# VectorE's loop over eight batches: three batches' chains interleaved, and a reciprocal step merged into the quotient

## What was changed

Three edits belong together.
- **Order.** DVE's list is written out anew, so that instructions of lag 0, 1 and 2 alternate in the rounds 0 to 7. In the last two rounds, where lag 0 has ended, a second list with nearly the old order is used (`at_end`). `slot_numbers` is cut in two steps. On PE, `residual_in` and the part of `positions` that needs no one-hot (`slots_so_far`) now stand ahead of `to_channels`.
- **Arithmetic.** `NR` is numerator and denominator times `R0` in one instruction of 512 elements, and `Y = (NR_den - 2)*NR_num`, which is the negated quotient. `DR` and `R` are gone: two instructions where there were three.
- **Sign.** `to_tokens` multiplies by a second constant, minus the identity, which POOL sets up at the start with a memset and an `affine_select`.

```diff
-        def run(stages):
+        def run(stages, at_end=None):
             for n in range(min(lag for lag, _ in stages), B + max(lag for lag, _ in stages)):
-                for lag, stage in stages:
+                for lag, stage in (at_end if at_end and n >= B else stages):
...
+            pool.memset(minus[:, :], 0.0).then_inc(s["minus_set"], 1)
...
+            pool.wait_ge(s["minus_set"], 1)
+            pool.affine_select(out=minus[:, :], in_=minus[:, :], compare_op=ALU.not_equal, fill=-1.0, base=0,
+                               pattern=[[-1, P]], channel_multiplier=1).then_inc(s["minus_set"], 1)
...
-            def newton_product(b, j):
+            def with_reciprocal(b, j):
                 dve.wait_ge(s["r0_ready"], HC * (b + 1))
                 dve.wait_ge(s["nd_done"], HC * (b + 1))
                 if b >= 2:
-                    dve.wait_ge(s["recip_done"], b - 1)
-                dve.scalar_tensor_tensor(out=DR[:, j], in0=ND[:, j, 0], scalar=-1.0, in1=R0[:, j],
-                                         op0=ALU.mult, op1=ALU.mult).then_inc(s["dr_done"], 1)
...
+                dve.tensor_tensor(NR[:, j], ND[:, j], R0[:, j].unsqueeze(1).to_broadcast([P, 2, HC, T]), ALU.mult)\
+                    .then_inc(s["nr_done"], 1)
+
+            def minus_quotient(b, j):
+                dve.wait_ge(s["nr_done"], b + 1)
                 if b >= 2:
                     dve.wait_ge(s["x1_ready"], b - 1)
-                dve.tensor_tensor(Y[:, j], ND[:, j, 1], R[:, j], ALU.mult).then_inc(s["y_ready"], 1)
+                dve.scalar_tensor_tensor(out=Y[:, j], in0=NR[:, j, 0], scalar=-2.0, in1=NR[:, j, 1],
+                                         op0=ALU.add, op1=ALU.mult).then_inc(s["y_ready"], 1)
...
-            run([(0, scan), (0, num_den), (-1, times_v), (0, others_stats), (1, stats), (1, mean_var), (1, variances),
-                 (2, top_logits), (2, top_experts), (2, picks_in_order), (2, one_hot), (2, earlier_picks),
-                 (0, newton_product), (0, newton_step), (0, quotient), (0, others_shift), (2, picked_slots), (2, slot_numbers)])
-
+            run([(0, scan), (0, num_den), (-1, times_v), (0, others_stats), (2, top_logits), (1, stats), (2, top_experts),
+                 (1, mean_var), (2, picks_in_order), (1, variances), (2, one_hot), (0, with_reciprocal), (2, picked_slots),
+                 (0, minus_quotient), (2, slot_sums), (0, others_shift), (2, earlier_picks), (2, slot_numbers)],
+                at_end=[(1, stats), (1, mean_var), (1, variances), (2, top_logits), (2, top_experts), (2, picks_in_order),
+                        (2, one_hot), (2, earlier_picks), (2, picked_slots), (2, slot_sums), (2, slot_numbers)])
...
+            pe.wait_ge(s["minus_set"], 2)
...
-                    last = nc.tensor.matmul(YT[j][:, h * P:(h + 1) * P], Y[:, j, h, :], ident[:, :], start=False,
+                    last = nc.tensor.matmul(YT[j][:, h * P:(h + 1) * P], Y[:, j, h, :], minus[:, :], start=False,
...
-            def positions(b, j):
+            def slots_so_far(b, j):
...
+
+            def positions(b, j):
...
-            run([(-1, to_channels), (0, residual_in), (2, positions), (1, normed_to_channels), (0, to_tokens), (1, logits)])
+            run([(0, residual_in), (2, slots_so_far), (-1, to_channels), (2, positions), (1, normed_to_channels), (0, to_tokens), (1, logits)])
```

More of the change, by code:

```diff
@@ L84, in xattn_moe @@
         ident = sb("ident", [P, P])
+        minus = sb("minus", [P, P])
         tri = sb("tri", [P, P], BF16)
@@ L118, in xattn_moe @@
         R0 = sb("R0", [P, 2, HC, T])
-        DR = sb("DR", [P, 2, HC, T])
-        R = sb("R", [P, 2, HC, T])
+        NR = sb("NR", [P, 2, 2, HC, T])
         Y = sb("Y", [P, 2, HC, T])
@@ L177, in xattn_moe @@
         FY = [bank[4 + j][:, :].rearrange("p (a c) -> p a c", a=2) for j in range(2)]
[L179 removed]
+        names = """colT_ready cols6_done x0_in x1_in v0_in v1_in col_in gw_in sh_in sdn_in zero_set consts ident_set minus_set tri_set
             st1_done mv1_done low_done ln_ve1_done rstd1_done nb1_done decay_e tf_clamped cols_done decay_done gwT_ready gwT_done
[L181 removed]
+            ek_ready ekv_ready xt_ready col0_done scan_done nd_done ln_ready r0_ready nr_done y_ready x1_ready st2_done
             mv2_done ve2_done ln_ve2_done rs2_done nm2_done one_rs2_done nb2_done n_ready base_ready nt_ready hT_ready lg_ready
@@ L476, in first_reciprocal @@
                 if b >= 2:
-                    act.wait_ge(s["y_ready"], b - 1)
+                    act.wait_ge(s["nr_done"], b - 1)
                     act.wait_ge(s["r0_ready"], HC * (b - 1))
@@ L641, in num_den @@
                 if b >= 2:
-                    dve.wait_ge(s["y_ready"], b - 1)
+                    dve.wait_ge(s["nr_done"], b - 1)
                 dve.tensor_tensor(ND[:, j, :, :, 0], XT[j][:, :, :, 0], top[:, :].unsqueeze(1).to_broadcast([P, 2, HC]),
@@ L725, in picked_slots, with slot_sums @@
                                   ALU.mult).then_inc(s["picked_done"], 1)
-            def slot_numbers(b, j):
+            def slot_sums(b, j):
                 dve.wait_ge(s["picked_done"], b + 1)
@@ L730, in slot_numbers @@
                     dve.tensor_reduce(slot_v[:, j, :], picked[:, j], AX.X, ALU.add).then_inc(s["slot_v_done"], 1)
-                    dve.wait_ge(s["slot_v_done"], b + 1)
+            def slot_numbers(b, j):
+                dve.wait_ge(s["slot_v_done"], b + 1)
+                with nc.allow_low_precision("row numbers are whole numbers below 2^15"):
                     dve.scalar_tensor_tensor(out=slot_all[:, b, :], in0=slot_v[:, j, :], scalar=-1.0, in1=slot_v[:, j, :],
                                              op0=ALU.mult, op1=ALU.max).then_inc(s["slot_ready"], 1)
-            run([(0, scan), (0, num_den), (-1, times_v), (0, others_stats), (1, stats), (1, mean_var), (1, variances),
-                 (2, top_logits), (2, top_experts), (2, picks_in_order), (2, one_hot), (2, earlier_picks),
-                 (0, newton_product), (0, newton_step), (0, quotient), (0, others_shift), (2, picked_slots), (2, slot_numbers)])
+            run([(0, scan), (0, num_den), (-1, times_v), (0, others_stats), (2, top_logits), (1, stats), (2, top_experts),
[3 more added lines that the diff above has]
+                        (2, one_hot), (2, earlier_picks), (2, picked_slots), (2, slot_sums), (2, slot_numbers)])
             dve.wait_ge(s["tot_ready"], 1)
```

7 lines of the change are left out of this document (removed).

## The computation

```python
x = x + wkv(time_decay, time_first, layernorm(x), ctx)      # a scan over the tokens
h = rmsnorm(layernorm(x)) * norm_w                          # (8*128, 256)
scores = softmax(h @ gate_w.T);  topk_w, topk_ids = top_k(scores, 4)
# every (token, pick) gets the next free row of its expert's buffer
routed = sum_k topk_w[k] * (silu(row @ w13_gate) * (row @ w13_up)) @ w2   # of expert topk_ids[k]
shared = (silu(h @ shared_gate_w) * (h @ shared_up_w)) @ shared_down_w
x = x + routed + shared
```

## Baseline

| | us |
|---|---|
| median of three runs | 169.73 |
| the three runs | 169.05, 169.73, 199.37 |
| the profiled execution, its time | 168.31 |
| its span in the trace | 166.6 |
| TensorE clock granted, mean over the span | 1.0 |
| busy: PE, DVE, ACT, POOL | 133.3, 119.5, 91.0, 84.4 |

### Profiler output for the unedited kernel

The page is one execution under the profiler, slowest core; times in us unless marked ns, Lnnn a source line. Parts: engine busy times, 40 slices in busy tenths (PEclk is TensorE's granted clock), DMA queues, the critical chain, the costliest instruction groups (busy, mean ns, idle before and its releaser), DMA issues.

```text
span 166.6 us, 2867 instructions
## 1 busy us (share of the span) xinstructions
PE 133.3 (80%) x740; PEld 112.4 (67%) x740; DVE 119.5 (72%) x423; ACT 91.0 (55%) x262; POOL 84.4 (51%) x104
## 2 busy tenths in 40 slices
PE   0235696976979579765979999999999999999691
PEld 0222485765767468544968997997998989888450
DVE  1489999999999864354797778777767688634471
ACT  3632794864853862313566889787774687300011
POOL 8100003675675666670157767777765667772000
PEclk9999999999999999999999999999999999999999
DMA  4999999999999932277999999999674341185987
GB/s 129 292 374 420 420 413 417 374 375 372 370 378 368 363 107 104 97 219 209 336 323 293 362 380 338 371 369 295 193 234 148 100 148 56 49 305 174 342 296 252
DMA packets 32433, 46.49 MB, mean 279 GB/s; under 512 B 3017, under 2 KB 27285, under 8 KB 32156
## 3 DMA queue, kind: packets, MB, share of 16 engines
q1 hardware_dynamic: 27936, 37.15, 65.7%
q0 software_dynamic: 3888, 8.53, 14.2%
q10 hardware_dynamic: 588, 0.54, 1.0%
HBM read 27.95 MB, written 20.48 MB: 291 GB/s over the span
## 4 chain that ended last, share of the span: by engine, by line
PE 41%; DVE 29%; DMA 12%; issue 8%; ACT 5%; POOL 2%; SPq 1%; ACTq 0%; POOLq 0%; DVEq 0%
PE bank L1051 19%; PE bank L1068 11%; DVE S L635 6%; PE bank L1037 5%; DMA w_all<-rows_out 5%; DVE ND L648 3%; DMA rows_in<-n_row,slot_all 2%; DMA rows_out<-w_all,pick_idx 2%; PE bank L1115 2%; DVE R L665 2%; DVE DR L658 2%; DMA xg<-rows_in 2%; PE bank L994 2%; DVE ekv L629 1%; DMA rows<-in_L_ffn_norm_w_dram 1%
## 5 line engine op out<-in xcount | busy, mean ns | idle before, releaser
L380 POOL DMA_INDIRECT rows_out<-w_all,pick_idx x49 | 48.3, 985 | 28.1 <-DVE w_all L872 9.4
L366 POOL DMA_INDIRECT rows_in<-n_row,slot_all x32 | 31.9, 998 | 37.8 <-DVE slot_all L732 30.2
L1051 PE MATMUL bank<-xT,w_all 128*128 128x128 f32 (+2 forms) x256 | 40.9, 303 | 1.7 <-ACT xT L535 0.7
L1051 PEld LDWEIGHTS bank<-xT,w_all 128*128 128x128 f32 x256 | 35.6, 191 | 4.2 <-issue 3.6
L535 ACT ACTIVATE xT<-bank,nws 128x256 f32<-128x256 f32 x64 | 26.9, 471 | 15.6 <-PE bank L1037 15.3
L1068 PE MATMUL bank<-w_all,act_t 128*128 128x256 f32 x92 | 25.3, 382 | 1.1 <-DVE act_t L866 1.1
L866 DVE TENSOR_TENSOR act_t<-sg,bank 128x256 f32<-128x256 f32 x32 | 13.4, 418 | 14.0 <-ACT sg L540 13.9
L1068 PEld LDWEIGHTS bank<-w_all,act_t 128*128 128x128 f32 x92 | 15.6, 191 | 2.5 <-issue 1.8
L1037 PE MATMUL bank<-ident,xg 128*128 128x128 f32 x92 | 15.5, 274 | 1.8 <-DMA xg<-rows_in 1.8
L540 ACT ACTIVATE sg<-bank 128x256 f32<-128x256 f32 x32 | 12.3, 383 | 8.6 <-PE bank L1051 7.9
L1037 PEld LDWEIGHTS bank<-ident,xg 128*128 128x128 f32 x92 | 11.7, 141 | 5.6 <-issue 2.9
(11 more groups left out here) (142 smaller groups left out, 230.1 us busy)
## 6 DMA issues: line engine op xcount, KB each, us to landing
w_all<-in_L_ffn_w_dram SPq DMA_DIRECT2D x12, 1024.0 KB, 14.3
rows_in<-w_all SPq DMA_DIRECT2D x8, 1056.0 KB, 12.4
xg<-rows_in SPq DMA_DIRECT2D x32, 264.0 KB, 5.2
w_all<-rows_out SPq DMA_DIRECT2D x2, 1024.0 KB, 5.1
w_all<-rows_out SPq DMA_DIRECT2D x2, 512.0 KB, 7.3
w_all<-rows_out SPq DMA_DIRECT2D x4, 256.0 KB, 7.9
rows_out<-w_all,pick_idx POOLq DMA_INDIRECT x49, 2.8
x_all<-in_x_dram SPq DMA_DIRECT2D x1, 768.0 KB, 5.3
```

Of the source, the lines that this page charges most:

```text
L366: pool.indirect_dma_start(rows_in, bass.IndirectOffsetOnAxis(ap=slot_all[:, b, k:k + 1], axis=0), n_row[:, b, :], None)\
L380: pool.indirect_dma_start(rows_out, bass.IndirectOffsetOnAxis(ap=pick_idx[:, e, a:a + 1], axis=0), yo[e][:, a, :], None, bounds_check=PICK ...
L1051: last = nc.tensor.matmul(FG[j][:, a, lo:lo + slots], w13_all[:, expert(e), h, a, :], xT[:, j, h, lo:lo + slots], start=(h == 0), stop=(h ...
```

## Forecast, written ahead of the run

DVE was taken to bound the front stage, busy 6.08 of 6.42 us a round. Gains of 0.34 + 0.3 + 4.0 - 0.1 = 4.5 us gave 164.9 us; range 163.0 to 167.3, 8 in 10.

## Measured

Change in run time: -2.6%.

The changed kernel takes 164.56 us in the median of four runs (164.22 to 165.11), against 169.39 before. The ratio is 0.974, 95% interval 0.970 to 0.978. Run again beside later experiments, six runs had a median of 164.42 us and a ratio of 0.969 (0.965 to 0.973). Both are faster, by 2.6 and 3.1%.

The account below looks back on a forecast made before the run.

Parts of the forecast that it names:

- The likeliest case: PE's count makes DVE wait in some rounds, gain 3.5 to 5.5 us, 163.9 to 165.9 us; 52 in 100.
- The sum: Gains over all rounds: 0.34 + 0.3 + 4.0 - 0.1 = 4.5 us, from the profiled 168.31 to 163.8.
- Spacing: On DVE, separating eight waiting pairs a round saves 0.115 us each, 0.92 us.
- The rival by which only the arithmetic counts: DVE spacing goes by instruction kind, not waits; a round gains 0.2 to 0.35 us, 167.8 us; 7 in 100.
- Round without a wait: A front-stage round in which DVE waits for nothing lasts 5.20 us, against 6.42 before.
- PE's queue: From the normed row's transposes to DVE's count 4.75 us; DVE waits 0.4, rounds alternate 5.2 and 5.6.
- Round 2: Following the short round 1, DVE waits 0.9 us for PE's count; gain 0.3 us, round about 6.1.
- The scan of round 7: DVE's scan in round 7 starts some 4.6 us earlier than 51.84.
- The arithmetic: On DVE, two instructions (`NR`, `Y`) in place of three take 0.96 us, not 1.31: 0.35 us less a round.
- After round 7: The last batch's statistics come 6.8 us after the scan, against 6.71 before: a loss of 0.1 us.
- POOL: Its scatters keep pace at 5.4 us a round, and the last batch starts when its row numbers come.

Follow-up runs that it names:

- e1: The changed kernel with the three old instructions (DR, R, Y) and the identity, so only the new DVE and PE orders; 163.88 us, ratio 0.967.
- e5: e4 with twelve DVE instructions of the rounds each also waiting for the instruction directly ahead, of another batch; 170.71 us, ratio 1.013.
- e4: The changed kernel with `residual_in` moved behind `positions` in PE's list; 162.10 us, ratio 0.960.
- e6: e1 (old arithmetic, new DVE order) with PE's order of e4; 163.32 us, ratio 0.967.
- e2: The changed kernel with the old orders of DVE and PE, so only the new arithmetic; 168.35 us, ratio 0.996.
- e10: e7 with the scatter of rank 3 of batch 5 issued behind rank 2 of batch 7; 162.88 us, ratio 0.962.
- e9: The changed kernel run again, nothing altered, beside later experiments; 164.42 us, ratio 0.969.
- e3: The changed kernel with `to_channels` ahead of `residual_in` and `slots_so_far` in PE's list, as before the change; 164.92 us, ratio 0.975.
- e8: Control to e5: the same twelve added waits on e4, each for the value of a batch earlier, already met; 163.36 us, ratio 0.970.
- e11: e4 with the scatter of rank 3 of batch 5 issued behind rank 2 of batch 7; 163.65 us, ratio 0.967.
- e7: e4 with the first shared expert's products on PE moved one place later each at the last batch; 161.99 us, ratio 0.961.

## Review

### Why the prediction was right, and where it was off

- **Time.** Forecast 164.9 us, measured 164.56 and 164.42. The likeliest case, PE's count late in part, is what happened. That the number fits so closely is in part luck. The sum was made for the profiled execution, 163.8 us, and that took 165.11: 3.2 us less than the 168.31 of before, not 4.5. The sum had no term for what was lost behind the row numbers (1.4 us, below), and the profiled execution of before happened to be 1.1 us under its median, that of the changed kernel 0.55 above.
- **Spacing.** Predicted 0.115 us a pair; e1 has 0.116 and e5 0.12. The Trainium skill (page "VectorE: DVE Perf Modes", "The DRAIN you can't avoid") has it that chaining without semaphores does not skip the flush and that the semaphore costs nothing extra. That does not hold here: the order alone gives 3.3%. A sentence of the same section, that a next instruction which is not held starts earlier, agrees with the rows: 0.08 us before the end of the one ahead. The rival by which only the arithmetic counts would have had 167.8 us.
- **Round without a wait.** Predicted 5.20. The changed kernel has none among the rounds 2 to 6; DVE is busy for 5.14 in a round, and e4, without the waits, has 5.09. `NR` was put at 0.69 and has a median of 0.685.
- **PE's queue.** Predicted 4.75 us from the transposes to DVE, measured 4.93. Two terms were taken in the wrong place of the queue: the residual takes 1.00 to the next start and not 0.85 where it follows the logits, and the logits 0.88 and not 0.71 ahead of it. `to_tokens` takes less (0.92, not 1.01). As predicted DVE waits ahead of `picked`, and what one round waits the next is spared. But that need not mean a round with a wait and one without. In e1 it does (5.25, 5.57, 5.26, 5.56). In the changed kernel DVE waits in each of the rounds 2 to 6, for 0.18, 0.36, 0.20, 0.34 and 0.24, where rounds 2, 4 and 6 were forecast: two neighbours always wait 0.54 to 0.58 together, against 0.4 in the forecast; by the forecast's own reckoning, how they share it follows from the first of them. The mean is 5.45, not 5.4.
- **Round 2** was put at 6.1 and has 6.13, but for another reason: the forecast had DVE wait 0.9 us ahead of `picked`, and it waited 0.18. It had lost 0.8 us before that against the later rounds, waiting for ACT's `ek`, for the logits and ahead of `variances`. e4, with no wait ahead of `picked`, still has 5.85 in round 2. The number is luck.
- **The scan of round 7** was put 4.6 us earlier and is 4.42 and 4.65 earlier.
- **The arithmetic** was entered with 0.35 us a round. About 0.23 of that are the two pairs of the Newton step, which the order separates as well; the merging is worth 0.16 (5.25 in e6, 5.09 in e4). Within the sum this was harmless, since the wait for PE was worked out behind it, but read as a share of the gain it was wrong: with PE's wait in the way it is worth nothing that shows (e1), in the old order 0.4% (e2).
- **After round 7** I had 0.1 us of loss. Here 0.3 were gained. The last statistics come 6.49 us after the scan, not 6.8: PE's transposes are at 4.92 and not 5.0, `to_tokens` follows after 0.48 and not 0.54, and it delivers in 1.06 and not 1.22.
- **POOL.** The prediction took the whole advance of the row numbers over. POOL starts 0.76 us after the numbers are written in the kernel before (66.80 to 67.56) and 1.15 after them in the changed one (62.06 to 63.21). In each profile where POOL is idle there, the distance is one of these two: 0.76 in before, e1, e6 and e10, 1.14 or 1.15 in the changed kernel, e9, e2, e3, e4, e5 and e8. In e11 POOL came straight from another scatter and started after 0.77. Before, e1 and e6 have no `minus` to set up, e10 and e11 have it and another order of the scatters, the others have it and the old order. So it belongs to POOL's program and not to chance. But `minus` does not delay each scatter: in e2 and e5, where POOL is idle ahead of the batches 2 to 5 as well, these start after 0.76 or 0.77, and only batch 7 after 1.15 or 1.14. Why is open. It costs 0.4 us here.
- **The rest of what was lost** lies in the expert stage. From POOL's scatter on, e4 keeps its advance (6.03 us at the scatter, 6.09 at the second expert's L1055 products, 72.98 against 79.07). The changed kernel has 4.35 at the scatter and 3.69 at those products. The granted clock, at 1.00 from 65.7 us, is 0.5 there, the lower of its two levels (1.2 GHz), from 69.1 to 72.5 us, and PE's shared products take 1.91 us for four and not 1.03:

```profile
68.00:70.00 2.00, 1.10 (x6) 1.03 (x6) 0.96 (x4) 0.00 (x0) 1.43 (x2) 0.77 0.80 199
70.00:72.00 2.00, 2.00 (x6) 1.27 (x5) 0.21 (x1) 0.84 (x2) 0.49 (x1) 0.50 0.50 187
```

  Since the clock's rise PE had stood still for 1.1 us (ahead of 66.98) and 0.9 (ahead of 68.99). That alone does not tell the two apart: e4, whose clock rises at 61.2, stood still for 2.4 and 0.9 us and kept 1.00. e9 has the same interval (68.6 to 72.0) and loses 0.56 us. That this is the cause of the 0.66 us is read from the rows; no experiment changed the clock by itself. The last 0.4 us, between the second expert's products and the end, stay open.

### What to carry to other kernels

On an engine whose instructions are short and each waits for the one ahead, put an independent instruction between them: it is worth 0.12 us for each pair here, and ten such pairs (e1, 1.16 us a round) were worth more than merging three instructions of the chain into two (0.16). Then walk the in-order queue of the engine that answers it, from its last fixed event to the value that is now asked for earlier, with the distances as they are in the new order; the slack that opened there decides how much of the gain remains, and moving work that is wanted later behind the wanted products (e4) got back the rest. When one engine's queue is back to back up to the hand-over, as POOL's is at the end, permuting it moves the wait from one consumer to the next.

### What was unexpected in the hardware

- Waiting for the directly preceding instruction costs 0.12 us on DVE although the data do not depend on it (e5: 12 waits, 1.46 us a round). The same waits on values a batch older cost nothing in eight of twelve places, and 0.2 us a round in all (e8).
- A granted clock printed as 1.00 need not be one. In eight of the thirteen profiles the first interval of the clock starts between 61 and 71 us. Until then the views print 1.00, but PE has the distances of the lower level, as in the changed kernel for four products of the same form, 1.70 us to the next start and later 0.87:

```profile
56.93 1.92 PE L998 MATMUL bank<-hT,sgu 128*128 128x256 f32 x4
58.63 0.90 PE L977 MATMUL bank<-gwT,hT 128*128 128x32 f32 x4
...
76.37 1.03 PE L1072 MATMUL bank<-w_all,act_t 128*128 128x256 f32 x4
77.24 0.38 PE L1041 MATMUL bank<-ident,xg 128*128 128x128 f32 x2
```

  So in e3, with the clock given as 0.50 from 47.2 to 64.2 us, four shared products (from 57.84 to the next instruction at 59.55) take the same 1.71 us as in e4 (55.25 to 56.96) with 1.00 printed. And a low mean clock is no sign of a slow run. The five profiles with means of 0.867 to 0.937 (e2, e3, e8, e10, e11) are those whose first interval starts early, at 21 to 44 us, with a stretch at the higher level. Six runs of e7 had 161.87, 161.94, 161.94, 162.03, 162.63 and 162.64 us at mean clocks of 0.909, 0.925, 0.893, 0.935, 1.0 and 0.999: the four with the low means are the faster ones. That theirs come from such a stretch too is likely but not shown, since none of these four was profiled.
- POOL's indirect scatters, 0.96 us alone, are up to 1.36 us long in the changed kernel (45.64; 1.18 at most before), and their mean rose from 998 to 1023 ns. It isn't the density of the rounds: e4, with the shortest, has a mean of 1000 ns, and e3, with longer ones, of 1050. In the changed kernel the five scatters above 1.2 us are those that start 0.16 to 0.27 us after `NR` does; in e4, from round 5 on, the one that starts 0.53 us after it takes 0.98 to 1.00. What holds them up was not tried.
